# Six PSUM banks split four and two between maxima and scores, where they were split three and three

**Profiler page.** The page is one execution under the profiler, slowest core; times in us unless marked ns, Lnnn a source line. Parts: engine busy times, 40 slices in busy tenths (PEclk is TensorE's granted clock), DMA queues, the critical chain, the costliest instruction groups (busy, mean ns, idle before and its releaser), DMA issues.

```text
span 1752.2 us, 33189 instructions
## 1 busy us (share of the span) xinstructions
PE 1535.3 (88%) x9518; PEld 537.0 (31%) x9518; DVE 1471.2 (84%) x2650; ACT 1255.1 (72%) x2404; POOL 329.2 (19%) x421
## 2 busy tenths in 40 slices
PE   4788898898998989889899898989899888898886
PEld 2222232333332323323333233323333233232332
DVE  5678899989897898979989799878989988889961
ACT  1067787777776777767777677767777777777774
POOL 3201011131202213021121212113031221200110
PEclk9999999999999999999999999999999999999996
DMA  4102131021211312102121211212111132120000
GB/s 126 42 27 57 32 86 28 27 75 28 57 28 33 76 33 64 39 10 75 33 76 33 51 28 33 74 35 62 40 33 52 32 75 51 32 51 17 21 16 24
DMA packets 66809, 79.40 MB, mean 45 GB/s; under 512 B 5440, under 2 KB 37312, under 8 KB 66624
## 3 DMA queue, kind: packets, MB, share of 16 engines
q1 hardware_dynamic: 66624, 77.09, 17.7%
HBM read 14.16 MB, written 8.39 MB: 13 GB/s over the span
## 4 chain that ended last, share of the span: by engine, by line
PE 56%; DVE 32%; issue 9%; DVEq 1%; ACT 1%; SPq 0%; DMA 0%; POOL 0%; ACTq 0%; POOLq 0%
PE MX L682 19%; PE CT L714 17%; DVE top_own L840 12%; DVE top_past L840 11%; PE Z L657 3%; PE Z L659 3%; PE Z L662 3%; PE Z L573 3%; PE SC L697 2%; DVE hT L909 1%; DVE recip L877 1%; DVE hg L905 1%; DVE ctx_past L886 1%; PE Z L629 1%; PE Z L652 1%
## 5 line engine op out<-in xcount | busy, mean ns | idle before, releaser
L757 ACT ACTIVATE probs<-SC 128x512 f32<-128x512 f32 x2048 | 1106.1, 599 | 318.1 <-PE SC L697 310.6
L840 DVE TENSOR_REDUCE top_own<-MX 128x1 f32<-128x512 f32 x1024 | 648.8, 683 | 117.9 <-PE MX L682 113.6
L840 DVE TENSOR_REDUCE top_past<-MX 128x2 f32<-128x512 f32 x1024 | 646.1, 685 | 93.3 <-PE MX L682 87.8
L682 PE MATMUL MX<-stack_k,stack_q 32*128 32x512 f32 x1024 | 306.1, 511 | 48.1 <-DVE top_own L840 32.0
L682 PE MATMUL MX<-stack_rk,stack_rq 32*128 32x512 f32 x960 | 288.6, 495 | 33.7 <-DVE top_past L840 32.2
L697 PE MATMUL SC<-stack_q,stack_k 32*128 32x512 f32 x1024 | 310.2, 497 | 0.0
L697 PE MATMUL SC<-stack_rq,stack_rk 32*128 32x512 f32 x960 | 296.9, 494 | 0.0
L714 PE MATMUL CT<-probs,past_values 128*32 128x512 f32 x2048 | 286.9, 619 | 1.6 <-ACT probs L757 1.2
L714 PE MATMUL CT<-probs,values 128*32 128x512 f32 x2048 | 274.0, 607 | 0.1
L682 PEld LDWEIGHTS MX<-stack_k,stack_q 32*128 32x128 f32 x1024 | 118.1, 187 | 403.4 <-DVE top_own L840 349.5
L682 PEld LDWEIGHTS MX<-stack_rk,stack_rq 32*128 32x128 f32 x960 | 113.5, 181 | 350.2 <-DVE top_past L840 317.4
(11 more groups left out here) (115 smaller groups left out, 1116.5 us busy)
## 6 DMA issues: line engine op xcount, KB each, us to landing
stack_q<-parts_q SPq DMA_DIRECT2D x64, 256.0 KB, 4.5
stack_k<-parts_k SPq DMA_DIRECT2D x64, 256.0 KB, 4.6
stack_rq<-parts_rq SPq DMA_DIRECT2D x60, 256.0 KB, 4.5
x_in<-x SPq DMA_DIRECT2D x16, 256.0 KB, 2.9
g_d<-g_new SPq DMA_DIRECT2D x16, 256.0 KB, 2.1
g_late<-g_d SPq DMA_DIRECT2D x16, 256.0 KB, 2.8
x_late<-x SPq DMA_DIRECT2D x16, 256.0 KB, 3.0
out<-x_late SPq DMA_DIRECT2D x16, 256.0 KB, 2.3
```

The costliest lines, as they stand in the source:

```text
L682: nc.tensor.matmul(MX[BANK[n]][:], qs[rows, group, st * 128:(st + 1) * 128], ks[rows, group, :], start=True, stop=True).then_inc(max_score ...
L757: nc.scalar.activation(probs[:, beat % PBUF, u, :], SC[BANK[n]][:], ACT.Exp, scale=SCALE).then_inc(exp_done, 1)
L840: nc.vector.tensor_reduce(top[kind][:, half, u, :, c, st], MX[BANK[n]][:].rearrange("p (w k) -> p w k", w=MW[kind]), AX_X, ALU.max, negate ...
```

**Starting point.**

| | before |
|---|---|
| median of 3 runs (lowest to highest) | 1752.94 us (1752.51 to 1762.63) |
| profiled execution: its own time, its span | 1753.99 us, 1752.2 us |
| TensorE matmul busy | 1535.3 us (88%) |
| VectorE busy | 1471.2 us (84%) |
| ScalarE busy | 1255.1 us (72%) |
| TensorE waited for VectorE's maxima ahead of MX matmuls | 68.8 us (36.8 + 32.0) |
| TensorE waited for ScalarE's exponentials ahead of SC matmuls | 3.8 us |
| ScalarE idle until an SC matmul | 310.6 us |
| exponentials, first start to last start | 90.0 to 1732.9 us |

**Computes.**

```python
xn = _layernorm(x)
q, k, v = (split_heads(lin(xn, W, b)) for W, b in ...)
attn = softmax(q @ k.T * SCALE);  output = lin(merge(attn @ v), Wo, bo)
rattn = softmax(rq @ rk.T * SCALE)          # rq from output, rk and rv from past_states[p]
recursive_output = merge(rattn @ rv).mean(axis=0)
gate = sigmoid(lin(concat(output, recursive_output), Wg, bg))
s = output * (1 - gate) + recursive_output * gate
x = x + s * silu(ffn(xn))
```

**Change tried.** The maxima now go round four banks and the scores round two. Block n of the maxima waits for the reader of block n - 4, and block n of the scores for the reader of block n - 2. The table that let a few blocks take the second oldest bank is gone, since 64 blocks of a stage are a multiple of both ring sizes. The order of the instructions on every engine stays as it was, and so does the number of PSUM banks.

```diff
-RING = 3
-SECOND_OLDEST = (57, 59)
+MX_RING, SC_RING = 4, 2
...
-def in_ring(s, n):
-
-    return TILES * s + (BEFORE[n] + 1)
+def in_ring(s, n, ring):
+
+    return TILES * s + (n - ring + 1)
...
-        MX = [psum(f"MX{n}", [128, S], F32) for n in range(RING)]
-        SC = [psum(f"SC{n}", [128, S], F32) for n in range(RING)]
+        MX = [psum(f"MX{n}", [128, S], F32) for n in range(MX_RING)]
+        SC = [psum(f"SC{n}", [128, S], F32) for n in range(SC_RING)]
...
-                if in_ring(s, n) > 0:
-                    pe.wait_ge(max_taken, in_ring(s, n).at(t))
-                nc.tensor.matmul(MX[BANK[n]][:], qs[rows, group, st * 128:(st + 1) * 128],
+                if in_ring(s, n, MX_RING) > 0:
+                    pe.wait_ge(max_taken, in_ring(s, n, MX_RING).at(t))
+                nc.tensor.matmul(MX[n % MX_RING][:], qs[rows, group, st * 128:(st + 1) * 128],
...
-                if in_ring(s, n) > 0:
-                    pe.wait_ge(exp_done, in_ring(s, n).at(t))
-                nc.tensor.matmul(SC[BANK[n]][:], ks[rows, group, st * 128:(st + 1) * 128],
+                if in_ring(s, n, SC_RING) > 0:
+                    pe.wait_ge(exp_done, in_ring(s, n, SC_RING).at(t))
+                nc.tensor.matmul(SC[n % SC_RING][:], ks[rows, group, st * 128:(st + 1) * 128],
```

More of the change, by code:

```diff
@@ L756, in probabilities @@
                     act.wait_ge(beats_done, (BEATS * s + (beat - PBUF + 1)).at(t))
-                nc.scalar.activation(probs[:, beat % PBUF, u, :], SC[BANK[n]][:], ACT.Exp,
+                nc.scalar.activation(probs[:, beat % PBUF, u, :], SC[n % SC_RING][:], ACT.Exp,
                                      scale=SCALE).then_inc(exp_done, 1)
@@ L840, in take_maxima @@
                 nc.vector.tensor_reduce(top[kind][:, half, u, :, c, st],
-                                        MX[BANK[n]][:].rearrange("p (w k) -> p w k", w=MW[kind]),
+                                        MX[n % MX_RING][:].rearrange("p (w k) -> p w k", w=MW[kind]),
                                         AX_X, ALU.max, negate=True).then_inc(max_taken, 1)
```

**Outcome.** Change in run time: +3.3%.

| | before | after |
|---|---|---|
| median (lowest to highest) | 1753.47 us (1752.51 to 1762.63), 4 runs | 1814.87 us (1809.32 to 1816.80), 4 runs |
| span of the profiled execution | 1752.2 us | 1814.6 us |
| mean granted clock of the profiled execution | 0.983 | 0.974 |
| TensorE waited ahead of MX matmuls for VectorE's maxima | 68.8 us | 0.3 us |
| TensorE waited ahead of SC matmuls for ScalarE | 3.8 us | 47.9 us |

The ratio is 1.033, with a 95% interval of 1.0294 to 1.0367: the change makes the kernel slower by about 61 us. The forecast was 1780 us, between 1750 and 1812.

A forecast was written before the change was run, and what follows sets the result against it. The prediction took TensorE's chain as the bound, at least 3.15 us a beat: 1613 us over 512 beats, plus 35 and 20, makes 1668 against 1643 today, 25 more, plus a few for the tail: 1780 us, between 1750 and 1812.

The forecast's parts named there:

- the wait that costs: On TensorE, S1 may start only when the previous S3 has its exponential, putting S1's 0.42 us behind the exponentials.
- the sum: Over 512 beats, 1613 us of floor plus 35 us and 20 us: 1668 us against 1643 us today.
- The floor of a beat: TensorE's chain from M2 to the next M2: at least 0.56 + 1.14 + 0.04 + 0.42 + 0.99 = 3.15 us.
- The two exponentials: ScalarE's exponentials of S2 and S3 within the beat: 0.54 + 0.60 us.
- What stands above the floor: Time on top of 1613 us over 512 beats: 35 us for loop turns and some 20 us for small tasks.
- the turns of the loop: Extra time above the floor over 512 beats where the loop turns: 35 us.
- TensorE's small tasks: Small tasks on Z that still arrive late: some 20 us above the floor.
- The other waits of the two banks: Waits of S0, S2 and S3 for exponentials under two score banks: the prediction gave them no term.
- The fourth bank for maxima: M1 waits for a maximum one block older, worth at most 68.8 us; no gain entered the sum.
- The tail: The stretch with scores alone at the end: adds a few us.
- The way to the other side: Four maxima banks smooth VectorE's late beats, nearly all 68.8 us return, ending near 1725 us; faster by over 1%: 0.07.

**Why the prediction was wrong.**

The forecast was 1780 us, slower by 27; the kernel took 1814.87 us, slower by 61. The direction and the wait that costs were right; the sizes of several terms were not, and the time lay 3 us above the range. That it came so close is luck: the two score banks alone cost 81 us, three times the forecast, and the fourth maxima bank, for which the sum took nothing, gave 20 of them back.

**Main cause.** TensorE works in beats of four maxima blocks (M0 to M3, each ahead of its score block) and four score blocks (S0 to S3), from which ScalarE takes the exponentials. With two score banks the second score block of each beat (S1) waits for the exponential of the fourth of the beat before (S3). That is the exponential for which the probabilities-times-values matmuls (CT), queued right behind S1, wait anyway. So S1's 0.42 us, which used to run beside the exponentials, stands between the last of them and CT, once a beat. With that one wait put into the kernel before, its three and three banks kept, the kernel took 1820.89 us against 1754.57: 66 us. With three maxima banks and two score banks it took 1835.55 us, 81 us more. Who waited agrees: before, CT's weight load waited 244 times for an exponential and SC's 27 times; after, CT's once and SC's 453 times. The longest row of TensorE's waits does not show this cost: the 47.9 us ahead of score matmuls are 6.9 us in the run with S1's wait alone, slower by 66 us, and 43.3 us in the run with the waits of S0 and S2 alone, slower by 15 us in the median and by 5 us at an equal granted clock.

**The bank rule.** The wait can't be dropped in a kernel with two banks: the Trainium skill (PSUM — Partial Sum Buffer, PSUM bank collisions raise a hardware error) says that the hardware neither arbitrates nor stalls when TensorE writes a bank that another engine reads, and that semaphores must guard it. No run here shows it, since none wrote a bank still being read.

**The floor of a beat: right.** The shortest beat that the new wait allows was put at 3.15 us, from the kernel before; the trace after has 3.13 us (818.80 to 821.93), and so has the run with S1 held alone. The two exponentials, put at 1.14 us, took 1.08, and each other term some 0.01 us more than put. Over 512 beats the 0.02 us hid 10 us of the miss.

**What stands above the floor: mis-sized, the step that failed.** The sum took the floor for every beat, plus 35 us for the turns of the loop and 20 us for TensorE's small tasks (the other matmuls, through the bank Z) that still arrive late. The trace has 1648.8 us for the 496 beats ahead of the tail, and 496 x 3.13 = 1552.5, so 96 us stand above the floor, not 55. The kernel before had already some 111 us there: raising each beat shorter than 3.13 us to the floor adds 71 us to its 1592.8, and 1592.8 + 71 - 1552.5 = 111. So the change took only about 15 us off the long beats, and the stretch grew by 56.0. Beats with much work of their own are over the floor whatever the banks, and the change hardly shortens them. The gate's two matmuls through Z make a beat of 3.77 us before (791.83 to 795.60) and 3.78 after (807.77 to 811.55); the six matmuls that end the feed-forward branch make one of 4.64 us after (796.82 to 801.46). In the kernel before:

```profile
791.83 1.07 PE L714 MATMUL CT<-probs,values 128*32 128x512 f32 x8
...
793.25 1.12 PE L652 MATMUL Z<-oT,W 128*128 128x512 f32 x2
794.21 1.02 PE L653 MATMUL Z<-rT,W 128*128 128x512 f32 x2
...
795.60 1.07 PE L714 MATMUL CT<-probs,values 128*32 128x512 f32 x8
```

In the kernel after:

```profile
796.82 1.07 PE L694 MATMUL CT<-probs,values 128*32 128x512 f32 x8
798.26 2.84 PE L642 MATMUL Z<-hT,wffn 128*128 128x512 f32 x6
801.46 1.07 PE L694 MATMUL CT<-probs,values 128*32 128x512 f32 x8
...
807.77 1.07 PE L694 MATMUL CT<-probs,values 128*32 128x512 f32 x8
809.21 1.13 PE L632 MATMUL Z<-oT,W 128*128 128x512 f32 x2
810.17 1.02 PE L633 MATMUL Z<-rT,W 128*128 128x512 f32 x2
```

A mean of 3.21 us a beat before hid short beats of 2.77 us and long ones of 3.8 or 4.6. The floor lengthens the short ones, and the long ones do not pay it back. The sum compared the new floor with the mean, where it should have raised each short beat to the floor and left the others.

**The other waits of the two banks: missed.** Only S1's wait was counted. S3 now waits for the exponential of S1 of its own beat, and where ScalarE has a small task first, S3 and all that is queued behind it go late, by 0.46 us in the beat looked at (783.15 to 783.61). With S3's wait alone in the kernel before it costs 22 us; with those of S0 and S2 too, 27 us. These do not add up with S1's 66 us: all four together, with three maxima banks, cost 81.

**The fourth bank for maxima: put at nothing.** The prediction named the 68.8 us of waits for maxima as its ceiling and took nothing off the sum for it. It gave back 20.7 us, the distance from three and two banks to four and two, 6 of them before the first score block. The row fell from 68.8 to 0.3 us, but it fell to 11.7 us with three maxima banks and two score banks as well: so most of that fall is not the bank's. Where M1 no longer waits, S1 behind it does.

**The tail: mis-sized.** The stretch at the end, with score blocks and no maxima blocks, was given "a few" us and took 12.6 more (62.0 us against 49.4). Part of that is the floor: at the full clock a beat, from CT to CT, took 2.67 us before (1715.26 to 1717.93) and takes 3.09 us after. Part is the clock, which was 0.89 over the tail before and 0.68 after; at the lower level a beat takes 4.55 us. In the kernel after, a beat at the full clock, one across the fall, and one at the lower level:

```profile
1749.01 1.06 PE L694 MATMUL CT<-probs,past_values 128*32 128x512 f32 x8
1752.10 1.07 PE L694 MATMUL CT<-probs,past_values 128*32 128x512 f32 x8
...
1755.49 1.94 PE L694 MATMUL CT<-probs,past_values 128*32 128x512 f32 x8
1760.05 1.94 PE L694 MATMUL CT<-probs,past_values 128*32 128x512 f32 x8
```

Eight beats of the tail take about 4.55 us after, where two took 4.54 and 4.36 us before. Six more of them, at 4.55 - 3.09 us each, make an estimate of 9 us of the 12.6 for the clock and leave some 4 for the wait. The Trainium skill (TensorE: Matmul & The Clock Gate, Part 1: The HAM clock gate) has the two levels as 1.2 and 2.4 GHz; by that the trace agrees, with 1.00 and 0.50 and nothing between them in stretches that hold one level only. Why it fell earlier is open: it fell as early in a run whose tail had none of the added waits.

**The way to the other side** that was named, late beats smoothed out by four maxima banks for a time near 1725 us, did not come: those banks gave the 20.7 us above and no more.

**What to carry to other kernels.**

A ring of banks is a rule on which reader a writer waits for. On an in-order engine, look at what is queued behind the writer: a wait that ends together with the next instruction's own wait still costs, because the writer's own time then runs after the event and not beside it. When a floor is put under a period that varies, raise the short periods one by one; comparing the floor with the mean credits the long ones with a gain that they don't make. And move every wait of the shorter ring through a period with a small task in it, not only the one that binds in a plain period. The longest row in a table of waits is not yet the costly one: put each wait alone into the old kernel and time it.

**What the runs showed of the hardware.**

The time of one and the same kernel goes with its mean granted clock. The kernel before took 1752.91 us at 0.984, 1761.68 at 0.979 and 1770.44 at 0.972; the changed one 1809.32 at 0.979 and 1816.80 at 0.974. At 0.979 for both the change costs 47.6 us (1809.32 - 1761.68), and at 0.980 for both 54.2 us (1813.39 - 1759.20), each by one execution of either kernel. So some 7 to 14 us of the measured 61 come with a lower granted clock, which was 0.974 to 0.980 in the four executions after and 0.983 in the profiled one before. In the two profiled executions it lies mostly in the tail: the main stretch had 0.99 in both, the tail 0.89 and 0.68. Whether the changed order of work brings the lower clock about was not tried.

In the tail of the changed kernel a beat of 3.09 us at the full granted clock becomes one of 4.55 us at half of it: the eight matmuls of CT go from 1.07 to 1.94 us, while a pair of exponentials takes 1.08 to 1.09 us at either level.
